# Narrow attentions: maxima from row-tiled bf16 matmuls, pair-wise schedule, part of the mask sums on VectorE, gate exponentials as GpSimd powers

**Profile.** How to read it: one execution, slowest core, us unless ns; L and a number is a source line. 1 busy time by engine, 2 the same in 40 slices (tenths; PEclk the granted TensorE clock), 3 DMA queues, 4 the chain that set the end, 5 groups by cost and what they waited for, 6 DMA issues and landing times.

```text
span 407.8 us, 6252 instructions; the slowest of 8 cores (399.0 to 407.8 us)
## 1 busy us (share of the span) xinstructions
PE 354.7 (87%) x2335; PEld 216.4 (53%) x2335; DVE 228.7 (56%) x561; ACT 195.8 (48%) x373; POOL 91.7 (22%) x91
## 2 busy tenths in 40 slices
PE   7629999879878998999997999999749988899884
PEld 2304554325523333889964666666548953555463
DVE  3898840693468822564447464654481137984244
ACT  1336775383136885543354443344244425666441
POOL 7970000020200002950020354454270000000000
PEclk9859999999879999999999799999978999999999
DMA  7599920006790006000074000000410000000000
GB/s 130 156 250 300 346 86 2 0 2 149 208 283 19 2 2 154 3 0 2 0 227 186 0 2 0 2 2 2 157 31 2 2 0 2 1 2 0 2 0 14
DMA packets 8642, 27.78 MB, mean 68 GB/s; under 512 B 1594, under 2 KB 3811, under 8 KB 7940
## 3 DMA queue, kind: packets, MB, share of 16 engines
q1 hardware_dynamic: 8034, 26.01, 22.4%
q10 hardware_dynamic: 578, 1.37, 1.1%
HBM read 25.92 MB, written 1.44 MB: 67 GB/s over the span
## 4 chain that ended last, share of the span: by engine, by line
PE 52%; issue 17%; DVE 15%; ACT 7%; DMA 7%; SPq 1%; POOL 1%; POOLq 0%; DVEq 0%; ACTq 0%
PE ps L726 10%; PE ps L1108 7%; PE ps L741 6%; PE ps L1140 4%; PE ps L410 3%; PE ps L463 3%; DVE mx L543 3%; PE ps L441 2%; DMA rows<-in_rows 2%; DMA attn_w<-in_attn_w 2%; PE ps L1086 2%; PE ps L976 2%; DVE junk L540 1%; PE ps L440 1%; PE ps L97 1%
## 5 line engine op out<-in xcount | busy, mean ns | idle before, releaser
L726 PE MATMUL ps<-xnT,weights_a 128*128 128x256 f32 x192 | 46.3, 393 | 8.1 <-ACT pbuf L764 5.4
L514 ACT ACTIVATE pbuf<-ps 128x512 f32<-128x512 f32 x80 | 44.3, 595 | 16.9 <-PE ps L441 16.2
L164 POOL TENSOR_TENSOR norm_st<-norm_st,half 128x2 f32<-128x2 f32 x8 | 5.6, 696 | 198.1 <-DVE norm_st L154 198.1
L410 PE MATMUL ps<-ks,qs 128*128 128x512 bf16 x96 | 34.8, 409 | 12.7 <-issue 7.1
L726 PEld LDWEIGHTS ps<-xnT,weights_a 128*128 128x128 f32 x192 | 36.3, 196 | 13.4 <-issue 7.1
L441 PE MATMUL ps<-qs,ks 128*128 128x256 bf16 x192 | 37.9, 273 | 0.6 <-ACT pbuf L514 0.5
L1186 ACT ACTIVATE pbuf<-ps 128x512 f32<-128x512 f32 x32 | 19.1, 597 | 37.7 <-PE ps L1108 37.7
L97 PE MATMUL ps<-identb 128*128 128x512 bf16 (+1 forms) x120 | 32.1, 397 | 2.4 <-POOL identb L1594 2.3
L1108 PE MATMUL ps<-weights_b,ks 128*128 128x256 f32 (+1 forms) x128 | 32.5, 399 | 0.0
L1223 DVE TENSOR_REDUCE mx<-ps 128x1 f32<-128x512 f32 x32 | 20.6, 685 | 15.7 <-PE ps L1086 15.4
L463 PE MATMUL ps<-pbuf,vs 128*9 128x256 f32 x384 | 28.7, 381 | 0.0
(11 more groups left out here) (252 smaller groups left out, 638.5 us busy)
## 6 DMA issues: line engine op xcount, KB each, us to landing
weights_a<-in_ffn_w SPq DMA_DIRECT2D x8, 512.0 KB, 12.3
weights_a<-in_ffn_w SPq DMA_DIRECT2D x2, 2048.0 KB, 12.9
ks<-k_slots SPq DMA_DIRECT2D x9, 384.0 KB, 6.9
wide<-in_wide_w SPq DMA_DIRECT2D x1, 2048.0 KB, 23.2
weights_b<-in_ffn_w SPq DMA_DIRECT2D x4, 512.0 KB, 25.5
weights_a<-in_ffn_w1a SPq DMA_DIRECT2D x4, 512.0 KB, 8.3
weights_a<-in_ffn_w1b SPq DMA_DIRECT2D x4, 512.0 KB, 9.9
k_slots<-kparts SPq DMA_DIRECT2D x9, 128.0 KB, 3.3
```

Of the source, the lines that this page charges most:

```text
L410: pe.matmul(A[q][:, :], c.qs[:, j, q * P:q * P + P], c.ks[:, j, :], start=True, stop=True).then_inc(s["s1"].sem, 1)
L514: act.activation(c.pT[g % 2][:, h % GROUP, 2 * hf:2 * hf + 2, :], scores, ACT.Exp).then_inc(s["exped"].sem, 1)
L726: ins = pe.matmul(c.ps[i % 4][:, g * S:g * S + S], w[:, e, f * P:f * P + P], c.xnT[:, :], start=True, stop=True)
```

**Starting point.**

| quantity | value |
|---|---|
| time, median of 3 runs | 407.41 us (407.16 to 408.36) |
| the profiled execution's own time | 409.59 us |
| its span on the slowest core (core 6) | 407.8 us |
| spans of the eight cores | 399.0 to 407.8 us |
| granted TensorE clock, core 6 | 0.954 |
| busy: PE, DVE, ACT, POOL | 354.7, 228.7, 195.8, 91.7 us |
| chain that ended last | PE 52%, issue 17%, DVE 15%, ACT 7%, DMA 7% |

**Reference program.**

```python
query, key_, value = split_heads(x @ Wq + bq), split_heads(ctx @ Wk + bk), split_heads(ctx @ Wv + bv)   # biases in layer 0
scores = einsum('bhqd,bhkd->bhqk', query, key_) / sqrt(8)
scores = where(mask == 0, -1e9, scores)              # layer 3: scores + bias
attn = softmax(scores, axis=-1)
x = x + merge_heads(attn @ value) @ Wo + bo
# gates of layers 1 and 2: logits = xn @ Wg + bg; weights = softmax of the two largest
```

**Change tried.**

- Q and K weights are permuted by head on the chip (`by_head`), so K's head h lies in partitions 8h to 8h+7. The maxima come from the first bf16 part alone: `qz` holds Q with all but one head of every 32 partitions zeroed, and two matmuls of 32 rows each, on different row groups of TensorE, give the scores of a pair of heads (`leading`). They need neither the slots nor the trip through DRAM.
- The maximum is split into two bf16 parts by GpSimd, for each pair of heads; the turned parts land in rows 96 and 97 of the bank that holds the pair's Q slots, so one ScalarE copy moves both. Rows 96 and 97 of `ks` are -1.
- The schedule goes by pairs, with `lead` pairs of maxima ahead (four in layer 0, two in layers 1 and 3). Matmuls of one tiling are put together, with six changes of tiling in a pair.
- VectorE adds the mask in 12 of 32 blocks of layer 0 and the bias in 20 of 32 blocks of layer 3 (before: 0 and 16).
- Layer 1's maxima include the key mask, by the operation of the other layers instead of a plain reduction.
- The gates of layers 1 and 2 take their exponentials as e to a power on GpSimd. The first input loads are split and reordered, kv1 moves behind attention 0, `attn_w3` is loaded ahead of kv1's trip, and the filler matmuls ahead of norms 1 and 2 are gone.

```diff
     def on_dve(self, i):

-        return self.biased and i % 2 != 0
+        return self.biased and (i % 2 != 0 or i % 8 == 6) or self.masked and i >= 4 * self.lead and i % 4 != 0
...
+    def head_rows(self, eng, i):
...
+        return eng.tensor_scalar(c.qz[:, i, :], c.qparts[:, 0, :], c.own[:, i:i + 1], None, ALU.mult)
...
+    def shifts(self, pe, b):
+
+        c, s = self.core, self.s
+        pe.wait_ge(*s["m_ready"].at(b + 1))
+        for k in range(2):
+            for q in range(QC):
+                at = k * S + q * P
+                ins = pe.matmul(c.ps[7][SHIFT_ROW:SHIFT_ROW + SHIFT_PARTS, at:at + P], c.mparts[:, q, 2 * b + k, :], c.identb[:, :],
+                                start=True, stop=True, skip_group_check=True)
+        ins.then_inc(s["m_tr"].sem, 1)
+
+    def gpsimd(self, pool):
+
+        c, s = self.core, self.s
+        for b in range(HP):
+            pool.wait_ge(*s["maxed"].at(4 * b + 4))
+            m, parts = c.mx[:, :, 2 * b:2 * b + 2], c.mparts[:, :, 2 * b:2 * b + 2, :]
+            high = parts[:, :, :, 0:1].rearrange("p q n o -> p q (n o)")
+            pool.tensor_copy(high, m).then_inc(s["m_high"].sem, 1)
+            pool.wait_ge(*s["m_high"].at(b + 1))
+            pool.tensor_tensor(parts[:, :, :, 1:2].rearrange("p q n o -> p q (n o)"), m, high, ALU.subtract).then_inc(s["m_ready"].sem, 1)
+
+    def leading(self, pe, u):
+
+        c, s = self.core, self.s
+        b, q = divmod(u, QC)
+        wait(pe, s["maxed"], 2 * u - 2)
+        for k in range(2):
+            j, i = (2 * b + k) % GROUP, (2 * b + k) // GROUP
+            if q == 0 and k == 0:
+                pe.wait_ge(*s["qz"].at(i + 1))
+            r = slice(PART_ROWS * j, PART_ROWS * j + PART_ROWS)
+            ins = pe.matmul(c.ps[2 * (u % 2) + k][:, :], c.qz[r, i, q * P:q * P + P], self.k16[r, :], start=True, stop=True)
+        ins.then_inc(s["s1"].sem, 1)
...
+        self.before_scores(pe)
+        self.pair_scores(pe, 0)
+        self.slots(pe, 1)
+        for b in range(HP):
+            more = b + lead < HP
+            if more:
+                self.leading(pe, 2 * (b + lead))
+            self.values_at(pe, b, 0)
+            if b + 1 < HP:
+                self.shifts(pe, b + 1)
+            self.scores(pe, 2 * b + 1, 0)
+            self.scores(pe, 2 * b + 1, 1)
+            if more:
+                self.leading(pe, 2 * (b + lead) + 1)
+            self.values_at(pe, b, 1)
+            if b + 2 < HP:
+                self.slots(pe, b + 2)
+            if b + 1 < HP:
+                self.pair_scores(pe, b + 1)
...
+    def gpsimd(self, pool):
+
+        s = self.s
+        pool.wait_ge(*s["shifted"].at(1))
+        pool.tensor_tensor(self.pr[:, :, :], self.core.euler[:, :].rearrange("p (t e) -> p t e", t=QC), self.lg[:, :, :], ALU.pow
+                           ).then_inc(s["exped"].sem, 1)
...
-                n1.tensor(pe, (c.ps[7], 9))
+                n1.tensor(pe)
...
-                n2.tensor(pe, (c.ps[7], 9))
+                n2.tensor(pe)
```

More of the change, by code:

```diff
@@ L200, in tensor @@
         c, s = self.core, self.s
-        pe.wait_ge(*c.attn_w_in[self.layer].at(16))
+        pe.wait_ge(*c.w_turned.at(c.wk_turned[self.layer]))
         pe.wait_ge(*c.ctx_in.at(16))
-        pe.matmul(self.banks[0][:, :], self.w[:, 1, :], c.ctxT[:, :], start=True, stop=True).then_inc(s["k_mm"].sem, 1)
+        pe.matmul(self.banks[0][:, :], c.wk[self.layer], c.ctxT[:, :], start=True, stop=True).then_inc(s["k_mm"].sem, 1)
     def tensor_v(self, pe):
@@ L207, in tensor_v @@
         if self.layer == 0:
[L208 to L211, removed]
+            pe.wait_ge(*c.attn_vo_in.at(16))
         for k in range(KC):
             ins = pe.matmul(self.banks[1][:, k * P:k * P + P], c.ctxT[:, k * P:k * P + P], self.w[:, 2, :],
-                            start=(self.layer != 0), stop=True, skip_group_check=True)
+                            start=True, stop=True, skip_group_check=True)
         ins.then_inc(s["v_mm"].sem, 1)
@@ L242, in vector @@
         dve.wait_ge(*s["k_ev"].at(1))
-        bias = c.cols[:, COLS["bk"]:COLS["bk"] + 1] if self.layer == 0 else 0.0
-        chain(dve.scalar_tensor_tensor(out=self.rest[:, :], in0=c.kfull[:, :] if self.layer == 1 else self.banks[0][:, :], scalar=bias, in1=self.parts[:, 0, :],
-                                       op0=ALU.add, op1=ALU.subtract))
+        if self.layer == 0:
+            chain(dve.scalar_tensor_tensor(out=self.rest[:, :], in0=self.banks[0][:, :], scalar=c.bqk[:, 1:2], in1=self.parts[:, 0, :],
+                                           op0=ALU.add, op1=ALU.subtract))
+        else:
+            chain(dve.tensor_tensor(self.rest[:, :], c.kfull[:, :], self.parts[:, 0, :], ALU.subtract))
         chain(dve.tensor_copy(self.parts[:, 1, :], self.rest[:, :]))
@@ L294, in __init__ @@
         super().__init__(core, f"attn{layer}", {
[L295 to L298, removed]
+            "q_mm": 1, "q_p0": 2, "qz": GROUP, "ch": 2, "q_split": 1, "s1": HEADS, "maxed": halves, "m_high": HP, "m_ready": HP, "m_tr": HP,
+            "slots_cp": HP, "s2": halves, "biased": self.dve_blocks(halves), "exped": halves, "pv": GROUPS, "u_cp": GROUPS, "u_tr": GROUPS,
+            "norm_ch": QC, "normed": QC, "a_tr": QC, "a_cp": QC, "wo": QC, "bo_in": int(layer == 0), "added": QC}, kind="narrow")
         core.x_ready = [self.s["added"].at(q + 1) for q in range(QC)]
         self.s2_done = self.s["s2"].at(HEADS * 2)
+        self.k16 = core.kparts[layer][:, 0, :]
+        self.rows = MASK_ROW + 1 if layer == 1 else MASK_ROW
     def on_dve(self, i):
-        return self.biased and i % 2 != 0
+        return self.biased and (i % 2 != 0 or i % 8 == 6) or self.masked and i >= 4 * self.lead and i % 4 != 0
     def dve_blocks(self, i):
@@ L311, in project @@
         pe.wait_ge(*self.norm.s["xT_cp"].at(QC))
-        pe.matmul(c.ps[0][:, 0:S], c.attn_w[self.layer][:, 0, :], c.xnT[:, :], start=True, stop=True).then_inc(s["q_mm"].sem, 1)
+        pe.wait_ge(*c.w_turned.at(c.wq_turned[self.layer]))
+        pe.matmul(c.ps[6][:, 0:S], c.wq_heads[self.layer], c.xnT[:, :], start=True, stop=True).then_inc(s["q_mm"].sem, 1)
     def project_scalar(self, act):
@@ L318, in project_scalar @@
         if self.layer == 0:
[L319 to L324, removed]
+            bias = c.bqk[:, 0:1]
+        act.activation(c.qparts[:, 0, :], c.ps[6][:, 0:S], ACT.Identity, bias=bias, scale=DH ** -0.5).then_inc(s["q_p0"].sem, 1)
@@ L325, in scalar_slots @@
+        act.activation(c.qfull[:, :], c.ps[6][:, 0:S], ACT.Identity, bias=bias, scale=DH ** -0.5).then_inc(s["q_p0"].sem, 1)
+        fetch_table(c, act, ACT.Exp)
+    def head_rows(self, eng, i):
         c, s = self.core, self.s
[L326 to L329, removed]
+        eng.wait_ge(*s["q_p0"].at(1))
+        return eng.tensor_scalar(c.qz[:, i, :], c.qparts[:, 0, :], c.own[:, i:i + 1], None, ALU.mult)
@@ L341, in project_vector, with project_gpsimd @@
[L341 to L345, removed]
+        dve.wait_ge(*c.own_done.at(1))
+        self.head_rows(dve, 0).then_inc(s["qz"].sem, 1)
+    def project_gpsimd(self, pool):
+        c, s = self.core, self.s
+        chain = Chain(pool, s["ch"])
+        pool.wait_ge(*s["q_p0"].at(2))
+        chain(pool.tensor_tensor(c.qrest[:, :], c.qfull[:, :], c.qparts[:, 0, :], ALU.subtract))
+        chain(pool.tensor_copy(c.qparts[:, 1, :], c.qrest[:, :]))
+        pool.tensor_tensor(c.qparts[:, 2, :], c.qrest[:, :], c.qparts[:, 1, :], ALU.subtract).then_inc(s["q_split"].sem, 1)
@@ new lines, in scores @@
+    def scores(self, pe, n, hf):
+        c, s = self.core, self.s
+        i, h, bank, R = 2 * n + hf, head_at(n), c.ps[4 + hf], self.rows
+        if i >= 2 and self.on_dve(i - 2):
+            wait(pe, s["biased"], self.dve_blocks(i - 1))
+        else:
+            wait(pe, s["exped"], i - 1)
+        for k in range(2):
+            kc, o = 2 * hf + k, bank[:, k * S:k * S + S]
+            extra = [c.mcol[:, kc, :]] if self.masked and not self.on_dve(i) else \
+                [c.fcol[:, m, kc, :] for m in range(3)] if self.biased and not self.on_dve(i) else []
+            for m, e in enumerate(extra):
+                pe.matmul(o, c.identb[:, :], e, start=(m == 0), stop=False)
+            ins = pe.matmul(o, c.ks[0:R, h, kc * P:kc * P + P], c.qs[0:R, n, :], start=not extra, stop=True)
+        ins.then_inc(s["s2"].sem, 1)
@@ new lines, in values @@
+    def values(self, pe, g, kc):
+        c, s = self.core, self.s
+        if kc == 0:
+            pe.wait_ge(*s["exped"].at(8 * g + 7))
+            wait(pe, s["u_cp"], g)
+        if kc == KC // 2:
+            pe.wait_ge(*s["exped"].at(8 * g + 8))
+        for i in range(GROUP):
+            ins = pe.matmul(c.ps[6][32 * i:32 * i + DH + 1, 0:S], c.vs[self.layer][:, kc, head_at(GROUP * g + i), :],
+                            c.pT[g % 2][:, i, kc, :], start=(kc == 0), stop=(kc == KC - 1), skip_group_check=True)
+        if kc == KC - 1:
+            ins.then_inc(s["pv"].sem, 1)
```

(160 more changed lines are left out.)

453 lines of the change are left out of this document (167 added, 286 removed).

**After the run.** Run time went down by 7.9%.

| kernel | median | lowest to highest |
|---|---|---|
| before | 407.88 us | 407.16 to 408.66 |
| changed | 375.79 us | 374.67 to 378.53 |

The ratio is 0.9213, with a 95% interval of 0.9149 to 0.9277: 32.1 us less. The profiled execution of the changed kernel took 375.56 us, its slowest core (core 2) spans 373.8 us. Some executions of these kernels lost several us or more because the cores of one die were granted a lower clock; from here on, times of whole runs and of stages are from the others.

The account below looks back on a forecast made before the run. The attentions' later stretches were taken as close to TensorE, with VectorE bounding layer 3 after the change. Gains of 11, 4, 4, 3 and 3 us sum to 25, less 5 of costs: 387 us, from 376 to 399.

Parts of the forecast that it names:

- the 5 us of costs: Set against the gain: some 144 tiling changes in three attentions, small GpSimd steps between maximum and score, fillers removed; 5 us together.
- Layer 0, 11 us predicted: Attention 0: maxima run while K travels, so the 9.7 us lead-in goes almost wholly; fewer mask sums give another 2 us.
- 2 us of mask sums: Layer 0: half of the mask sums leave TensorE, worth 2 us.
- The 9.7 us: Layer 0's lead-in after the first score matmul at 28.77 us, TensorE mostly feeding maxima; predicted to go almost wholly.
- Layer 1, 4 us predicted: Attention 1: four maxima instead of twelve ahead of the first pair; eight at 0.69 us are 5.5 us, 4 counted.
- Layer 3, 7 us predicted: Attention 3: 4 us from the same lead of maxima, 3 us from TensorE's fewer sums, with VectorE then bounding the stage.
- the 4 counted: Layer 3: the same lead of maxima as in the other layers, worth 4 us.
- The 3 us for fewer bias sums: Layer 3: TensorE loses a quarter of 14.8 us of bias sums and some score time; 3 us, as VectorE then bounds.
- Gates, 3 us predicted: Two gates: powers on GpSimd drop table switches, one in the chain with 1.28 us; with earlier loads 3 us.
- the slower rival: Each of 144 tiling changes drains TensorE about 0.2 us and the clock drops at two unfilled norms: 412 us; faster given 0.93.

**Why the prediction was wrong.**

It gave 387 us, from 376 to 399; the kernel took 375.79 us. The direction was right, the gain of 20 us (25 less 5 for new costs) was too small by 12. Its largest miss is layer 1, where it put what stands ahead of the first maximum at nothing; its reasons for the gates, for half of layer 3 and for the 5 us of costs did not hold either.

The main cause of the measured 32.1 us is the time between each narrow attention's norm and its first scores with keys on the partitions, the lead-in. On the profiled slowest cores it fell by 15.7 us in layer 0 (33.6 to 18.0), 13.5 in layer 1 (22.2 to 8.7) and 6.4 in layer 3 (15.0 to 8.6), while the rest of these stages grew by 6.1 us together. The second cause is 6.0 us in the expert stage of layer 2, from one wait that the change adds to GpSimd. At the medians over all cores the three attentions gained 12.5, 8.3 and 5.9 us, net of that growth, and layer 2's expert stage 6.0.

- **Layer 0, 11 us predicted, 12.5 measured.** The step held for the most part: the maxima run while K travels. With them made to wait for K, attention 0 took 10.4 us more (the kernel 388.25 us, 12.5 more than the changed one, as attention 1 also grew by 5.3 on its two slowest cores). It was put together wrongly, though: 9 us of lead-in and 2 us of mask sums, where the lead-in gave 15.7 and the rest took 3.2 back, half of it by a lower granted clock. The 9.7 us were read from a window that began at the first score matmul, 28.80 us, as if K had come only then. K's loads ended at 24.03 us, and TensorE waited until VectorE had turned the masks, at 28.56 us; these 4.7 us were left out. The change takes 12 of 32 mask blocks from TensorE, not half, and with all of them back on it layer 0's rest took 36.6 to 36.7 us instead of 36.4: the 2 us were 0.2 to 0.3.
- **Layer 1, 4 us predicted, 8.3 measured: the step that failed most.** It counted eight maxima fewer ahead of the first scores and nothing else; in the traces 13 had begun before the first scores and 7 do now. From the first maximum to the first scores it is 5.7 us less at the median, and the rest grew by 2.5, so 3.3 us net, near the 4. With eight put back (four pairs ahead) attention 1 took only 2.2 us more, its rest being shorter again by the same 2.5. What it put at nothing is the time ahead of the first maximum, 9.3 us before and 4.2 now: 5.0 us. VectorE's split of layer 3's K and its index steps had been queued there. With these alone put back the first maximum came 3.2 us later and the attention took 7.1 us more, as the granted clock fell from 1.00 to 0.64 and 0.82. The other 3.9 us are what that kernel loses to the clock; before the change the rest ran at 1.00, and only the lead-in showed it, with 0.81 and 0.72. The diff as printed leaves these moved lines out; the whole kernel shows the order, with the split queued ahead of the attention's maxima. Not tried alone: layer 3's weights loaded earlier and the filler matmuls removed. In the trace of before TensorE waited until 107.03 us for those weights, and the norm's transposes stood behind V and nine fillers until 112.28 us, though their input was there at 109.36. The Trainium skill, "TensorE: Matmul & The Clock Gate", Part 1, has two levels, 1.2 GHz after idleness and 2.4 GHz after sustained work. The windows agree: 1.00 is the upper level throughout, and the means of 0.64 and 0.82 lie between the two.
- **Layer 3, 7 us predicted, 5.9 measured, for half the reason.** The lead-in gave 6.4 us against the 4 counted. Of these 4.4 lie between the first maximum and the first scores, as counted, and 2.0 ahead of the first maximum, whose cause was not tried. The 3 us for fewer bias sums on TensorE do not exist: with the sums divided as before, attention 3 took 50.85 us instead of 50.71, though TensorE was busy 1.8 us more and VectorE 1.9 us less. The prediction had VectorE bound the stage after the change, yet its own terms for VectorE, 20.5 us of maxima and 20 additions of 0.69, come to 34.3 us, below TensorE's 37.25; measured were 31.1 for VectorE and 38.1 for TensorE, of 42.1.
- **Gates, 3 us predicted, 7.5 measured, for another reason.** The prediction's reason was fewer table loads. With the exponentials back on ScalarE the changed kernel lost 0.5 us in layer 1's stage and nothing in layer 2's. The 6.0 us of layer 2's come from GpSimd: its passes over layer 3's bias had run beside VectorE's gate steps, which took 2.18, 1.07 and 2.17 us instead of 0.29, and ScalarE, in order, stood 5.42 us at the gate's exponential ahead of the experts' work. The kernel before with these passes behind the gate, and nothing else changed, took 401.94 us beside 407.12, with the stage at 34.49 us. The other 1.0 us of layer 1's stage has the same mark, three gate steps of 0.65 us beside GpSimd's casts, but was not tried alone. By the Trainium skill, "SBUF — State Buffer", "SBUF: two separate sides", a VectorE instruction with two SBUF inputs and a GpSimd instruction that reads SBUF hold their shared pair of ports one at a time, for a whole instruction. The trace agrees, with each VectorE step of layer 2's gate ending 0.15 us behind the GpSimd pass that it met.
- **The 5 us set against the gain were not found as such.** At granted clock 1.00 the rests grew by 1.6, 2.5 and 0.4 us. The 2.5 of layer 1 are maxima that moved behind the first scores, and with eight put ahead again layer 3's rest took 40.1 us, less than the 41.7 before the change; the 1.6 of layer 0 were not taken apart. A tiling change costs about 0.1 us on TensorE, half of the 0.2 that the slower rival assumed and no row had shown, and what it pays for is worth more: with the maxima on all rows, and so fewer changes, attention 1 took 1.5 and attention 3 0.6 us more, the kernel 376.81 us, 1.0 more. The Trainium skill, "TensorEngine Tiling (Array Packing)", "Key Properties", says that a change of tiling mode drains TensorE. The trace shows 0.1 us more from start to start at a change, and not what the engine does in it. Layer 0's expert stage, behind the norm without fillers, grew by 0.7 us.

What paces the rest of the stages is settled in part. With maxima on all rows TensorE was busy 1.0 us more in layer 0's rest and 1.4 more in layer 1's, and these rests grew by 1.0 and 1.4 us, so the added time counted in full there; in layer 3 it was 0.5 of 1.2 us. With the mask and bias sums back on TensorE, and so off VectorE, nearly nothing came through. It was not tried what an addition on VectorE costs by itself.

**What to carry to other kernels.**

Look for what stands between a stage's input and its first useful result, on every engine's queue, before costing the steady part: it is where 35.6 us of lead-in went, and 3.2 us of later work put back ahead of the first maximum cost 7.1 us here, because TensorE's granted clock fell while it waited. A busy share near 90% on TensorE does not say what taking work from it is worth: 1.4 us of its own added work came through whole in layer 1, while 1.8 us of sums exchanged with VectorE in layer 3 made 0.15. When an instruction in one place takes several times what the same form takes elsewhere, look at what GpSimd does at that moment; a wait that moves GpSimd's work out of the way was worth 5.2 us by itself.

**What the runs showed of the hardware.**

- A GpSimd power of 128x16 took 2.90 us; one of 128x2 takes 0.70 us, and ScalarE's exponential of 128x16 0.22 us. In layer 2's gate the longer power was still free, as the stage took the same with either.
- VectorE's step of 128x128 with two inputs in SBUF took 2.18 us beside a GpSimd pass of 2.12 us, and 0.29 us alone.
- Two matmuls of 32 rows on different row groups took 0.31 us to the next start, change of tiling included; two of 128 rows took 0.53 us. The change into them took 0.1 us.
- 3.2 us of later work in front of the first maximum cost 7.1 us, with the granted clock at 0.64 and 0.82 behind it.
